# Twelve weight rooms instead of four for the experts' blocks of a four-part transformer kernel

## The diff under test

The weights get twelve rooms of 1024 floats per partition: four buffers of their own (W1 and W2 of one block now side by side), four in q2T, two in k2T and two in v2. Nine blocks' weights are fetched before SyncE waits for the scatter, three more after the first two transfers of sorted rows; block j then waits for the "down" of block j - 12. The four semaphores of the weights now count three blocks each, and TensorE waits once per three blocks. The order of row fetches and result stores in SyncE's queue is written anew. Before the first fetch SyncE waits for the zeros' transfer, which reads q2T.

```diff
+WSLOTS, WSHARE, WAHEAD = 12, 3, 9
...
-            wb1 = [eb(f"wb1_{i}", [P, FF]) for i in range(4)]
-            wb2 = [eb(f"wb2_{i}", [P, FFC * D]) for i in range(4)]
+            wb = [eb(f"wb{i}", [P, FF + FFC * D]) for i in range(4)]
...
+            wide = [buf[:, :, :].rearrange("p h t -> p (h t)") for buf in (q2T, k2T, v2)]
+            rooms = [buf[:, :] for buf in wb] + [buf[:, i * (FF + FFC * D):(i + 1) * (FF + FFC * D)] for buf in wide
+                                                 for i in range(buf.shape[1] // (FF + FFC * D))]
+            wb1, wb2 = [room[:, 0:FF] for room in rooms], [room[:, FF:FF + FFC * D] for room in rooms]
...
-                    e.wait_ge(wt_in[j % 4], 32 * (j // 4 + 1))
+                    if j % WSHARE == 0:
+                        e.wait_ge(wt_in[j // WSHARE % 4], 32 * WSHARE * (j // WSLOTS + 1))
...
             def weights(j):
-                if j >= 4:
-                    e.wait_ge(S.down_mm, j - 3)
+                done = wt_in[j // WSHARE % 4]
+                if j >= WSLOTS:
+                    e.wait_ge(S.down_mm, j - WSLOTS + 1)
...
             e.wait_ge(S.ids_dve, 1)
-            for j in range(3):
+            e.wait_ge(S.xs_zero, 16)
+            for j in range(WAHEAD):
                 weights(j)
             e.wait_ge(S.sorted_out, 16 * SEQS * TILES)
             rows(0)
             rows(1)
-            for j in range(3, ITEMS):
-                if j % TILES == 3 and j // TILES >= 2:
-                    results(j // TILES - 2)
+            for j in range(WAHEAD, WSLOTS):
                 weights(j)
-                if j % TILES == 1 and j // TILES + 1 < QUADS and j // TILES >= 1:
-                    rows(j // TILES + 1)
-            results(QUADS - 2)
+            for k in range(ITEMS):
+                g = k // TILES
+                if k % TILES == 1 and g + 2 < QUADS:
+                    rows(g + 2)
+                if k + WSLOTS < ITEMS:
+                    weights(k + WSLOTS)
+                if k % TILES == 2 and g:
+                    results(g - 1)
             results(QUADS - 1)
```

More of the change, by code:

```diff
@@ L690, in items_tensor @@
                     e.wait_ge(*early_freed(before))
-                    e.wait_ge(wt_in[j % 4], 32 * (j // 4 + 1))
+                    if j % WSHARE == 0:
+                        e.wait_ge(wt_in[j // WSHARE % 4], 32 * WSHARE * (j // WSLOTS + 1))
                     e.wait_ge(S.xsT_copied, j // TILES + 1)
                     for c in range(FFC):
-                        ins = mm(e, proj[bank][:, c * P:(c + 1) * P], wb1[j % 4][:, c * P:(c + 1) * P],
+                        ins = mm(e, proj[bank][:, c * P:(c + 1) * P], wb1[j % WSLOTS][:, c * P:(c + 1) * P],
                                  xsT[j // TILES % 2][:, j % TILES * P:(j % TILES + 1) * P])
@@ L702, in items_tensor @@
                     for c in range(FFC):
-                        ins = mm(e, scores[j % 2][:, 0:D], hb[j % 2][:, c, :], wb2[j % 4][:, c * D:(c + 1) * D],
+                        ins = mm(e, scores[j % 2][:, 0:D], hb[j % 2][:, c, :], wb2[j % WSLOTS][:, c * D:(c + 1) * D],
                                  start=c == 0, stop=c == FFC - 1)
@@ L1103, in weights @@
             def weights(j):
-                if j >= 4:
-                    e.wait_ge(S.down_mm, j - 3)
+                done = wt_in[j // WSHARE % 4]
+                if j >= WSLOTS:
+                    e.wait_ge(S.down_mm, j - WSLOTS + 1)
                 owner_of = e.value_load(ids[0:1, j:j + 1], min_val=0, max_val=EXPERTS - 1)
[L1107 to L1110, removed]
+                e.dma_start(wb1[j % WSLOTS], io["w1"][:, bass.DynSlice(owner_of, 1), :].rearrange("p e f -> p (e f)")
+                            ).then_inc(done, 16)
+                e.dma_start(wb2[j % WSLOTS], io["w2"][:, bass.DynSlice(owner_of, 1), :, :].rearrange(
+                    "p e c d -> p (e c d)")).then_inc(done, 16)
             def rows(g):
```

## What the kernel has to compute

```python
logits = jnp.einsum('bsd,de->bse', x.astype(jnp.float32), router_W) + router_b
probs = jax.nn.softmax(logits, axis=-1)
top1 = jnp.argmax(probs, axis=-1)
mask = jax.nn.one_hot(top1, N_EXPERTS, dtype=x.dtype)      # N_EXPERTS 8
gates = mask * probs.astype(x.dtype)
h = jax.nn.relu(jnp.einsum('bsd,edf->besf', x, W1) + b1[:, None, :])   # 128 -> 512
y = jnp.einsum('besf,efd->besd', h, W2) + b2[:, None, :]               # 512 -> 128
out = jnp.einsum('bse,besd->bsd', gates, y)
```

## Baseline

| what | value |
|---|---|
| median of 3 runs | 2338.09 us (2335.46 to 2340.38) |
| profiled execution | 2334.78 us, span 2332.9 us |
| mean granted TensorE clock | 0.954 of full speed |
| TensorE / VectorE / ScalarE / GpSimd busy | 88% / 73% / 53% / 55% of the span |
| scatter, first issue to landing of the last | 121.5 to 143.5 us |
| the 24 blocks, first "up" to last "down" | 148.4 to 208.9 us |
| a weight transfer (wb<-in_w, 256 KB), issue to landing | 3.5 us median |

### Profiler output for the unedited kernel

How to read it: one execution, slowest core, us unless ns; L and a number is a source line. 1 busy time by engine, 2 the same in 40 slices (tenths; PEclk the granted TensorE clock), 3 DMA queues, 4 the chain that set the end, 5 groups by cost and what they waited for, 6 DMA issues and landing times.

```text
span 2332.9 us, 77184 instructions
## 1 busy us (share of the span) xinstructions
PE 2052.1 (88%) x32120; PEld 1285.8 (55%) x32120; DVE 1710.3 (73%) x4331; ACT 1238.5 (53%) x2343; POOL 1294.5 (55%) x1151
## 2 busy tenths in 40 slices
PE   5545898798679999999999999999999999999985
PEld 2345556566445555556555555655555555555652
DVE  3512556556478988878888888888888888887863
ACT  3223444345245566656666666655666656666652
POOL 2120655555366766665665757556666655666630
PEclk8668999999899999999999999999999999999998
DMA  3046000000344344335334353434433454343321
GB/s 112 5 153 187 5 1 6 5 1 1 114 112 118 107 105 109 99 92 166 95 97 110 98 156 95 116 96 134 122 88 108 105 147 108 93 107 100 102 61 32
DMA packets 120025, 214.02 MB, mean 92 GB/s; under 512 B 13304, under 2 KB 32128, under 8 KB 118528
## 3 DMA queue, kind: packets, MB, share of 16 engines
q1 hardware_dynamic: 118656, 206.99, 32.4%
q0 software_dynamic: 1024, 2.10, 0.3%
HBM read 139.59 MB, written 56.89 MB: 84 GB/s over the span
## 4 chain that ended last, share of the span: by engine, by line
PE 56%; DVE 18%; issue 8%; POOL 8%; ACT 4%; DMA 4%; SPq 1%; DVEq 0%; ACTq 0%; POOLq 0%
PE ring L343 20%; PE sc L343 10%; PE ring L346 8%; PE av L343 8%; PE slow L343 8%; POOL rot L1652 2%; DVE sums L1733 2%; DVE rot L1718 2%; DMA xs<-xT 2%; POOL rot L1639 2%; DVE n L1722 1%; DVE sinp L1711 1%; DMA vd<-va 1%; POOL prod L983 1%; PE slow L346 1%
## 5 line engine op out<-in xcount | busy, mean ns | idle before, releaser
L1639 POOL TENSOR_TENSOR rot<-rot,rn 128x512 f32<-128x512 f32 x384 | 401.2, 1045 | 565.5 <-DVE rn L509 565.5
L343 PE MATMUL ring<-wl,xs 128*128 128x512 f32 x1152 | 593.0, 619 | 38.9 <-DMA xs<-xT 19.5
L1652 POOL TENSOR_TENSOR rot<-rot,sinp 128x512 f32<-128x512 f32 x384 | 485.5, 1273 | 29.8 <-DVE rot L1718 29.3
L1512 ACT ACTIVATE sq<-ring 128x512 f32<-128x512 f32 x384 | 229.2, 597 | 265.0 <-PE ring L343 263.8
L1711 DVE TENSOR_TENSOR sinp<-ring,table 128x512 f32<-128x512 f32 x384 | 263.5, 686 | 128.8 <-ACT sq L1512 75.5
L343 PEld LDWEIGHTS ring<-wl,xs 128*128 128x128 f32 x1152 | 188.6, 192 | 179.2 <-issue 99.7
L343 PEld LDWEIGHTS av<-probT,vw 64*64 64x64 f32 x12288 | 200.2, 135 | 141.5 <-issue 139.1
L1718 DVE TENSOR_TENSOR rot<-ring,table 128x512 f32<-128x512 f32 x384 | 261.0, 680 | 0.0
L1722 DVE TENSOR_REDUCE n<-sq 128x8 f32<-128x512 f32 x384 | 259.2, 675 | 0.0
L343 PE MATMUL av<-probT,vw 64*64 64x32 f32 x12288 | 221.2, 220 | 25.1 <-issue 23.3
L346 PE MATMUL ring<-ident,rot 128*128 128x128 f32 x1536 | 232.0, 277 | 4.0 <-DVE rot L1718 3.0
(11 more groups left out here) (216 smaller groups left out, 3224.5 us busy)
## 6 DMA issues: line engine op xcount, KB each, us to landing
vw<-vd SPq DMA_DIRECT2D x384, 256.0 KB, 4.7
vd<-va SPq DMA_DIRECT2D x96, 512.0 KB, 2.7
wb<-in_w SPq DMA_DIRECT2D x48, 256.0 KB, 3.5
wl<-in_wl SPq DMA_DIRECT2D x6, 1536.0 KB, 8.4
wl<-in_wl SPq DMA_DIRECT2D x6, 576.0 KB, 9.5
wl<-in_wl SPq DMA_DIRECT2D x24, 128.0 KB, 9.4
xs<-xT SPq DMA_DIRECT2D x24, 128.0 KB, 5.2
xf<-xT SPq DMA_DIRECT2D x24, 128.0 KB, 4.6
```

The costliest lines, as they stand in the source:

```text
L343: return e.matmul(out, lhsT, rhs, start=start, stop=stop, skip_group_check=True)
L1512: e.activation(sq[k % 2][:, :, :], src, ACT.Square).then_inc(S.square_act, 1)
L1639: e.tensor_tensor(x[:, :, :], x[:, :, :], rn[n % 3][:, PARTS[i] * 8:(PARTS[i] + 1) * 8].unsqueeze(2).to_broadcast([P, 8, DL]), ALU.mult).t ...
L1652: e.tensor_tensor(rot[k % 8][:, :, :], rot[k % 8][:, :, :], sinp[k % 2][:, :, :], ALU.add).then_inc(S.rot_pool, 1)
```

## A guess before measuring

The prediction took late weight transfers, not TensorE, to bound the routed blocks: 2338.1 us, less 11.9 for ended waits, plus 1 for a later scatter end, gives 2327 us, range 2322 to 2333.

## On the chip

Run time stayed within half a per cent, down by 0.49%.

| | before | changed |
|---|---|---|
| median of 13 runs each | 2340.78 us (2335.46 to 2353.65) | 2328.82 us (2323.59 to 2336.3) |
| profiled execution's span | 2332.9 us | 2331.7 us |
| scatter, first issue to landing of the last | 121.53 to 143.51: 21.98 us | 124.22 to 146.19: 21.97 us |
| 24 blocks, first "up" to end of last "down" | 148.43 to 208.94: 60.5 us | 151.02 to 200.37: 49.4 us |
| "up" of block 3 to "up" of block 23 | 49.72 us | 38.82 us |

The ratio of the changed kernel to the one before is 0.9951, 95% interval 0.9937 to 0.9966: 11.5 us faster (8 to 15).

A forecast was written before the change was run, and what follows sets the result against it.

The forecast's parts named there:

- -11.9 us for the 24 blocks: Block 3 to block 23: ending the weight waits cuts 49.7 us to 37.8 us, removing 11.9 us.
- TensorE waits for the weights of most blocks: Routed blocks: weights bound the pace; block 10 idles 1.36 us; lead grows from about four to some 20 us.
- The pace of unhindered blocks: Blocks 3 to 23: 16 steps of 1.79 us and 4 with a transpose of 2.30 us, 37.8 us.
- The scatter's allowance of 1 us: Scatter: fetching nine blocks instead of three beside it ends it later, allowed at 1 us.
- The way to a slower kernel: Added fetches stretch sixteen scatters (10 us), delay last landing and first rows (7 us): about 2343 us; slower 0.04.
- all of it lies on the path to the end: Blocks 3 to 23: all 49.7 us set the end, since the later attention starts after the last block.

## Looking back

### Why the prediction was right

It forecast 2327 us, by a sum of -11.9 us for the 24 blocks and +1 us for the scatter; measured were 2328.82 us, 11.5 us (8 to 15) less than before by the ratio.

- **The main cause is the time between a weight fetch and its use.** The prediction said that TensorE waits for the weights of most blocks, and that twelve rooms end these waits. With four rooms block j's fetch waits for block j - 4, was issued 4.6 us before its use (block 10), and TensorE stood idle 9.2 of the 49.72 us from block 3 to block 23; 13 of the 20 blocks after block 3 started 0.09 us after their weights landed. With twelve rooms block 12's fetch is issued 18.8 us ahead, TensorE stands idle 0.9 us, and the stretch takes 38.82 us, 10.9 us less. With the twelve rooms kept, only three blocks fetched ahead of the scatter and each later fetch held back to a lead of four, the kernel took 2340.24 us, a ratio of 1.0003 (0.9991 to 1.0015) to the kernel before: the rooms alone give nothing. The Trainium skill, "DMA: Bandwidth & Descriptors", section "Rules for kernel authors", says to issue a DMA early and wait on its semaphore late; the traces agree, by the 10.9 us of the stretch.
- **The pace of unhindered blocks was read rightly from the few that had their weights in time, but for small errors on both sides.** The prediction took 1.79 us per block and 2.30 us with a transpose, which gave 37.8 us for that stretch. The changed kernel took 38.8: the term was 1.0 us too hopeful. It left out the "downs" that wait for result stores, which cost 1.3 us; with the stores issued two blocks earlier the stretch took 37.48 us, with TensorE busy throughout. And it read the 2.30 us behind block 10, which itself came out of a wait; an undisturbed step with a transpose takes 2.22 us in the changed kernel (163.46 to 165.68), and 16 x 1.79 + 4 x 2.22 is 37.5.
- **The scatter's allowance of 1 us was not needed.** The prediction added it for a later end of the scatter. From its first issue to the landing of its last transfer the scatter took 21.98 us before and 21.97 us with nine blocks fetched beside it. The margin was small: the last of these weights landed at 143.70 us, and the last scatter was issued at 143.97. What a tenth block would have cost no run shows.
- **That the sum met the measurement so closely is in part luck.** The two misses, 1.0 us each, have opposite signs and cancel: 10.9 us were won in the stretch, 10.9 forecast in net.
- **The way to a slower kernel, scatters slowed by 0.6 us each and late landings, didn't happen.** On GpSimd the first two scatters took 1.20 and 1.54 us in both kernels, and the others 0.96. The transfers themselves did get slower, as told below, but SyncE waits for all sixteen, and the last landed as soon as before. The first rows landed 2.8 us after their issue, 2.9 before.
- **That all of it lies on the path to the end held.** The last "down" of the changed kernel comes 8.6 us earlier in the profile although its scatter began 2.7 us later, and the early layers end 9.6 us earlier. That the two profiled spans differ by only 1.2 us is no loss of the gain: the six-layer part varied from 1716.8 to 1728.2 us over six profiles with the same code there, and the changed kernel's profile is the longest.
- **How much of the change is needed.** Eight rooms with six blocks ahead of the scatter took 2325.54 us, ratio 0.9941 (0.9926 to 0.9956), not told apart from twelve rooms. Twelve rooms with three blocks ahead took 2337.11 us, ratio 0.9984 (0.9970 to 0.9997): there the weights of the nine blocks left over stood in the queue ahead of the third group's rows, for which TensorE waited 3.7 us. No block there waited for weights.

### What to carry to other kernels

Where a loop waits for its prefetches, compare the time from the release of a buffer to its next use with issue plus landing; blocks of the same loop that had their data in time show the pace to expect. The gain is the sum of the differences in pace, which here was more than the idle time (10.9 us against 8.4), less what other waits keep. Buffers of a later stage are free rooms until that stage writes them, and enough rooms are enough: eight did what twelve did. A longer lead puts more fetches into one in-order queue, so look what else stands in that queue behind them: here the rows of a later group were issued 6.7 us later when the weights of ten blocks stood before them instead of four, and stores behind fetches kept two copies waiting.

### What the runs showed of the hardware

The scatter's transfers landed 4.2 us after issue in the median with nine blocks fetched beside them, where it was 3.6 us with six and 2.2 us with three, and yet the last, issued when the fetches were through, landed as before. The lines of DMA issues in the stretch from 120 to 146 us, before and changed:

```profile
sorted<-x,slot POOLq DMA_INDIRECT x16, 2.2
```

```profile
sorted<-x,slot POOLq DMA_INDIRECT x16, 4.2
```

The Trainium skill, "DMA: Bandwidth & Descriptors", section "Queues, rings and completion order", says that a DMA engine takes turns between the queues that have work for it, packet by packet. The trace agrees with it as far as it goes: the scatters, on GpSimd's queue, were slowed by the weights on SyncE's and not held behind all of them.

After a stall of 3.74 us, in the kernel with three blocks ahead of the scatter, TensorE's granted clock was 0.63 over the following 4 us: in windows of 1 us it was 0.5 from 167 to 170 us, the lower of its two levels of 1.2 and 2.4 GHz, and 1.00 from 170 on. The "up" behind the stall took 1.91 us where it takes 1.06, so this wait for data cost more than its length. The waits for weights of the kernel before, 1.4 us at most, left the clock at 1.00 in its stretch.
